# A tile's output products move to the head of the step, between the turns of the newest tile

**Profile.** How to read it: one execution, slowest core, us unless ns; L and a number is a source line. 1 busy time by engine, 2 the same in 40 slices (tenths; PEclk the granted TensorE clock), 3 DMA queues, 4 the chain that set the end, 5 groups by cost and what they waited for, 6 DMA issues and landing times. The chain is left out here.

```text
span 2077.7 us, 48080 instructions
## 1 busy us (share of the span) xinstructions
PE 2020.2 (97%) x11971; PEld 1869.0 (90%) x11971; DVE 1690.2 (81%) x5270; ACT 1465.5 (71%) x3800; POOL 1393.7 (67%) x3270
## 2 busy tenths in 40 slices
PE   7999999999999999999999999999999999959997
PEld 6988889999999999999999999999999999848996
DVE  5788888888888888888888888888888888758997
ACT  5777777777777777777777777776777777637775
POOL 3566666666666676666666666667676666655776
PEclk9999999999999999999999999999999999979999
DMA  7101111211111111111111111111111111127995
GB/s 201 30 30 52 39 49 47 105 60 48 44 52 52 44 52 52 43 48 52 47 41 52 48 43 52 52 43 52 52 43 49 52 48 40 35 73 251 280 297 192
DMA packets 92549, 153.01 MB, mean 74 GB/s; under 512 B 17477, under 2 KB 68427, under 8 KB 92274
## 3 DMA queue, kind: packets, MB, share of 16 engines
q1 hardware_dynamic: 74292, 99.22, 16.5%
q0 software_dynamic: 17280, 50.62, 6.4%
q10 hardware_dynamic: 704, 0.10, 0.0%
HBM read 95.71 MB, written 56.92 MB: 73 GB/s over the span
## 5 line engine op out<-in xcount | busy, mean ns | idle before, releaser
L438 PE MATMUL bank<-wT_hi,own_hi 128*128 128x384 f32 x1536 | 513.3, 334 | 2.5 <-ACT bank L682 2.5
L440 PE MATMUL bank<-wT_hi,own_lo 128*128 128x384 f32 x1536 | 514.0, 335 | 0.0
L439 PE MATMUL bank<-wT_lo,own_hi 128*128 128x384 f32 x1536 | 513.1, 334 | 0.0
L452 PE MATMUL bank<-own_hi 128*128 128x512 f32 x768 | 324.2, 422 | 4.8 <-ACT bank L696 4.3
L454 PE MATMUL bank<-own_hi,own_lo 128*128 128x512 f32 x768 | 302.7, 394 | 0.0
L453 PE MATMUL bank<-own_lo,own_hi 128*128 128x512 f32 x768 | 300.2, 391 | 0.0
L438 PEld LDWEIGHTS bank<-wT_hi,own_hi 128*128 128x128 f32 x1536 | 288.4, 188 | 3.0 <-issue 1.9
L440 PEld LDWEIGHTS bank<-wT_hi,own_lo 128*128 128x128 f32 x1536 | 288.4, 188 | 0.0
L439 PEld LDWEIGHTS bank<-wT_lo,own_hi 128*128 128x128 f32 x1536 | 288.3, 188 | 0.0
L705 ACT ACTIVATE bank<-bank,sum_own 128x384 f32<-128x384 f32 x256 | 141.4, 552 | 208.1 <-issue 178.5
L1232 POOL TENSOR_TENSOR own_lo<-hT,own_hi 128x384 fp32r<-128x384 f32 x256 | 260.6, 1018 | 16.1 <-ACT own_hi L748 15.6
(11 more groups left out here) (217 smaller groups left out, 5551.6 us busy)
## 6 DMA issues: line engine op xcount, KB each, us to landing
stage<-buckets SPq DMA_DIRECT2D x71, 388.0 KB, 4.5
x_in<-in_x_dram SPq DMA_DIRECT2D x128, 192.0 KB, 2.6
x_res<-in_x_dram SPq DMA_DIRECT2D x128, 192.0 KB
adj_in<-in_adj_dram SPq DMA_DIRECT2D x128, 64.0 KB, 2.6
buckets<-pads SPq DMA_DIRECT2D x9, 388.0 KB, 4.9
out_dram<-out_rows,row_ids POOLq DMA_INDIRECT x142
buckets<-rows,dest_words POOLq DMA_INDIRECT x128, 2.7
w_top<-in_L_ffn_w_dram SPq DMA_DIRECT2D x2, 768.0 KB
```

The source lines that it names most:

```text
L438: pe.matmul(o, hi, w_hi(l, m, c), start=False, stop=False, skip_group_check=True)
L439: pe.matmul(o, hi, w_lo(l, m, c), start=False, stop=False, skip_group_check=True)
L440: last = pe.matmul(o, lo, w_hi(l, m, c), start=False, stop=(c == C - 1), skip_group_check=True)
L452: pe.matmul(own_bank[:], hi, own_w_hi, start=False, stop=False, skip_group_check=True)
```

**Timings so far.**

| what | before |
|---|---|
| time, median of 3 | 2076.92 us |
| profiled execution: time, span | 2079.43 us, 2077.7 us |
| busy, whole span: PE, PEld, DVE, ACT, POOL | 97%, 90%, 81%, 71%, 67% |
| 1930 to 1980 us: PE, DVE, ACT, POOL busy of 50.00 us | 50.00, 47.98, 38.30, 36.80 |
| 1930 to 1980 us: granted clock, DMA share, GB/s | 1.00, 0.91, 280 |

**Task.**

```python
# x: 128 x 128 x 384 f32;  x1 = x + two graph layers of layernorm(x)   (not touched here)
def ffn(x, enc_w, enc_b, sw_w, sw_b, w1, b1, w2, b2):      # x = layernorm(x1), 16384 tokens
    x_enc = xt @ enc_w + enc_b
    route_prob = softmax(x_enc @ sw_w + sw_b)              # 8 experts
    onehot = one_hot(argmax(route_prob), 8)
    h = einsum('td,edr->ter', xt, w1) + b1[None]           # 384 -> 64
    h = gelu(h) * onehot[..., None]
    out = einsum('ter,erd->td', h, w2) + onehot @ b2       # 64 -> 384
    return out * max(route_prob)
out = x1 + ffn(layernorm(x1), ...)
```

**Change tried.** In TensorE's program the output products of tile i-4 move from the end of step i to its head. The first turn of tile i-1 comes first, then the four output products with one turn behind each, then the last turn, then the w1 products of tile i-2. All products, banks and semaphores stay as they were, and so do the other engines' programs.

```diff
-                    def turn(j, k):
+                    def wait_turn(j, k):
                         pe.wait_ge(n2_act_ready, j + 1)
                         pe.wait_ge(n2_dve_ready, j + 1)
...
+                    def turn_chunk(k, n):
+                        c, t = divmod(n, T)
                         first, last_bank = turn_banks[k % 2]
...
+                        chunk = pe.transpose(o[:, t * P:(t + 1) * P], n2_rows[k % 2][:, t, c * P:(c + 1) * P], ident[:])
+                        if n == C * T - 1:
+                            chunk.then_inc(turned, 1)
...
-                    def output(j, k):
+                    def output(j, k, turned_k):
...
                             pe.matmul(o, gelu_top[k % GELUS][:, rows], w2_top[:, e, :], start=True, stop=False)
+                            if turned_k is not None:
+                                turn_chunk(turned_k, 2 * t + 1)
                             pe.matmul(o, gelu_bottom[k % GELUS][:, rows], w2_bottom[:, e, :], start=False, stop=True
                                       ).then_inc(y_done, 1)
+                            if turned_k is not None:
+                                turn_chunk(turned_k, 2 * t + 2)
 
                     def step(i, k):
-                        if there(i - 1):
-                            turn(i - 1, k - 1)
+                        turning = there(i - 1)
+                        if turning:
+                            wait_turn(i - 1, k - 1)
+                            turn_chunk(k - 1, 0)
+                        if there(i - OUTPUT):
+                            output(i - OUTPUT, (k - OUTPUT) % RING, k - 1 if turning else None)
+                        if turning:
+                            for n in range(2 * T + 1 if there(i - OUTPUT) else 1, C * T):
+                                turn_chunk(k - 1, n)
                         if there(i - 2):
                             hidden(i - 2, k - 2)
-                        if there(i - OUTPUT):
-                            output(i - OUTPUT, (k - OUTPUT) % RING)
                         next_word(pe, words)
```

More of the change, by code:

```diff
@@ L1485, in turn @@
                             pe.wait_ge(last_copied, j - 1)
+                    def turn_chunk(k, n):
+                        c, t = divmod(n, T)
                         first, last_bank = turn_banks[k % 2]
[L1487 to L1492, removed]
+                        o = first[:, c * TILE:(c + 1) * TILE] if c < 2 else last_bank[:, 0:TILE]
+                        chunk = pe.transpose(o[:, t * P:(t + 1) * P], n2_rows[k % 2][:, t, c * P:(c + 1) * P], ident[:])
+                        if n == C * T - 1:
+                            chunk.then_inc(turned, 1)
                     def hidden(j, k):
```

**Predicted.** TensorE was taken to bound the expert stage; a loop through VectorE's combine would take 4.64 us a tile against 2.67, adding 138 us over 70 tiles: 2076.9 + 138 = 2215 us, range 2195 to 2250.

**Outcome.** Slower: a run takes 13.1% more time than it did.

The changed kernel took 2350.55 us (2347.66 to 2351.81, 4 runs) against 2077.02 us for the kernel before in the same runs: ratio 1.1315, 95% interval [1.1299, 1.133]. That is 273.5 us more, where 138 were forecast. The graph stage is unchanged; everything lies in the expert stage, whose first turns start at 1868.19 us (1869.84 before).

A forecast was written before the change was run, and what follows sets the result against it.

The forecast's parts named there:

- What bounds the stage: Expert stage: TensorE bounds the kernel, its chain without a gap at 2.67 us a tile; VectorE has little slack too.
- The loop: Expert stage, each step: outputs wait for VectorE's combine behind the gelu; 4.64 us against 2.67, 138 us over 70 tiles.
- outputs and turns: Loop's stretch from output start to w1 start: 4 x 0.18 + 5 x 0.11 = 1.27 us.
- the first half of combine: Loop's stretch on VectorE before TensorE is woken for the outputs: about 0.57 us.
- The clock: Slow-side rival: idle stretches bring TensorE to 1.2 GHz, the loop's 2.7 us of products double, near 2405 us; one chance in ten.
- Waking TensorE: Loop's last link, from combine's first half to the first output: about 0.05 us, estimated from the gelu's 0.04.
- The possible gain: Expert stage: hidden weight loads save at most about 0.08 us a tile, 2071 us if combine doesn't hold outputs; faster: 0.02.

**Why the prediction was right about the loop and wrong about the time.**

**Main cause.** The change puts the output products of a tile right behind the w1 products of a later one. The outputs need the PSUM banks that VectorE's combine, the step that writes the output rows, has to read first, and VectorE reaches that combine only after the gelu of the w1 products just finished. TensorE then stands idle 2.23 us in every tile, and the idle stretch lets its clock fall. With TensorE's program left as changed and VectorE's combine alone moved ahead of that gelu work, the kernel took 2082.93 us instead of 2350.55.

**What bounds the stage: right.** The prediction said that TensorE bounds the expert stage. It ran without a gap before, 50.00 us of 50.

**The loop: right, and its size right for a full clock.** The prediction summed the loop of a tile to 4.64 us and its loss to 138 us. With six products added per tile in the wait, which kept the clock at 1.00, the loop took 4.76 us and the kernel 141.8 us more than before (2220.3 against 2078.55). The 0.12 us between 4.64 and 4.76 are outputs and turns (1.35 us from the first output to w1, summed as 1.27) and the first half of combine (0.60 or 0.61, summed as 0.57).

**The clock: the step that failed.** The prediction gave the fall of the clock one chance in ten and left it out of both sum and range. It happened: over the stage the granted clock was 0.75 on average, and in a tile looked at closely 0.54 to 0.56 in most of the burst of products, near the lower level of 1.2 GHz. The changed kernel's loop took 5.15 us early in the stage at full clock and 6.77 us later: 1.62 us a tile, some 107 us over about 66 tiles. As a rival the fall was over-priced at 2405 us, because it was priced as if all 2.7 us of products in the loop doubled. The mean of 0.75 says that the lower level held for only about half of each loop, and a part of each burst looked at ran at 1.00. The Trainium skill (TensorE: Matmul & The Clock Gate, HAM oscillation) describes a kernel in which a DMA wait in each pass, about 3 to 5 us long, lets the clock fall so that every pass pays for it. This case agrees that nearly every pass pays, with 2.38 us for w1 products that took 1.30, and here a wait of 2.23 us was enough.

**Waking TensorE: mis-sized.** For the start of the first output after combine the prediction took 0.05 us, from ScalarE, which started its gelu 0.04 us after TensorE. It was 0.43 us, and the idle stretch 2.23 us instead of about 1.9. The instructions that compute the weights' address started only after the wait; with six added products ahead of the wait, which use the same address, it was 0.04 us. That the address work is the reason is read from this order and was not tested alone. The difference of the full-clock loops, 5.15 - 4.76 = 0.39 us, is about 27 us over 70 tiles.

**The sum as measured.** 142 us of loop, about 107 of clock and about 27 of late starts after the wait make 276; measured were 273.5. The first comes from a run, the other two from differences of loop times in the traces. Without the clock's part the changed kernel would by these figures have taken about 2246 us, an estimate, just inside the range of 2195 to 2250: it was the clock that took the time out of it.

**The possible gain: right that it was small, and it was none.** The prediction allowed at most 0.08 us a tile for weight loads hidden by the interleaving. A turn and an output product cost 0.11 and 0.18 us of the chain next to each other as well as apart. With the waits removed, the interleaved order was still 5.4 us slower than the kernel before.

**Still open.** What stretches the first output of many tiles from 0.18 to about 0.4 us when the waits are gone was not tested. Nor was why the clock fell in nearly every loop of the changed kernel and in hardly any with 1.67 us of idling.

**What to carry to other kernels.**

Before moving an instruction group forward on a full engine, list what it waits for on the other engines in their program order: a wait is satisfied only after everything that stands ahead of the releasing instruction there, and here that included the result of the group just passed. When a change opens a gap of a few microseconds in every pass of a TensorE loop, sum the loop twice, at full and at lower clock, and give the lower one real weight. If the order is wanted for other reasons, move the other engine's work with it, as with combine here.

**What the runs showed that I had not expected.**

- Kernels whose idling differs by about half a microsecond a loop had very different clocks. With 2.23 us idle in a loop it fell in nearly every tile (0.75 on average); with 1.67 us idle, in the kernel with all turns ahead of the outputs, it was 0.99; with 1.12 us idle, in the kernel with six added products, it was 1.00. The kernels differ in the work they do between the gaps as well, so this is no threshold; in the kernel at 0.99 the clock fell after an idle stretch of 1.85 us and did not after one of 1.84.
- The clock was lower while TensorE worked and mostly full while it stood still. In the tile at 2002 us it was 1.00 in the gap and for the first 0.65 us of products, then 0.54. The place of the fall moved: in the burst at 1887.31 us it was 0.50 from the first product on, which took 0.68 us instead of 0.44, and 1.00 again before the burst's end.
- Six useless products per tile made the changed kernel 130 us faster (2220.3 against 2350.55 us), about 107 of them through the clock by the reading above.
- Where the register work for an address stood between the wait and the product, the product started 0.43 us after its release; where products ahead of the wait had used the address already, it started after 0.04 us.
